# Two-layer masked graph attention on one core: the second layer's attended rows are split by GpSimd from an SBUF copy, with new orders of work

## The diff under test

For the second layer's four pairs, ScalarE copies the attended rows (scaled by 1/PLANE) from the PSUM bank to an fp32 tile in SBUF, and GpSimd makes ot_hi and then ot_lo from that tile. The bank's reader is now ScalarE's copy. The first layer's two pairs stay as they were. The orders of all engines and the places of the banks are new; some tasks lie one step later (up to seven graphs in flight), and the fill and drain lists are new with them.

```diff
+        ot_copied = {u: sem(f"ot_copied{u[0]}_{u[1]}") for u in VIA_POOL}
@@ bank_reader
             if name == "pv":
+                if tuple(at) in VIA_POOL:
+                    return ot_copied[tuple(at)], g + 1
                 return ot_lo_done[at[0]], pair_count(at[0], g, at[1])
@@ scalar
+            def copy_attended(layer, pair, g):
+                act.wait_ge(pv_done[layer], pair_count(layer, g, pair))
+                if g:
+                    act.wait_ge(ot_lo_done[layer], pair_count(layer, g - 1, pair))
+                nc.scalar.activation(ot_copy[layer, pair][:], bank_of("pv", layer, pair)[:, 0:NODES], ACT.Copy,
+                                     scale=1.0 / PLANE).then_inc(ot_copied[layer, pair], 1)
@@ gpsimd
+            def attended_hi(layer, pair, g):
+                pool.wait_ge(ot_copied[layer, pair], g + 1)
+                if g:
+                    pool.wait_ge(wo_done[layer], g)
+                nc.gpsimd.tensor_copy(ot_hi[layer][:, pair, :], ot_copy[layer, pair][:]).then_inc(ot_hi_done[layer], 1)
+
+            def attended_lo(layer, pair, g):
+                pool.wait_ge(ot_hi_done[layer], pair_count(layer, g, pair))
+                nc.gpsimd.tensor_tensor(ot_lo[layer][:, pair, :], ot_copy[layer, pair][:],
+                                        ot_hi[layer][:, pair, :].bitcast(f32), ALU.subtract).then_inc(ot_lo_done[layer], 1)
@@ orders
 PE_ORDER = (
-    ("xt", -1), ("scores", 1, 0, -3), ("proj", 1, 5, -3), ("proj", 1, 3, -3), ("scores", 1, 1, -3),
-    ("proj", 0, 1, -1), ("pv", 1, 1, -4), ("pv", 0, 0, -2), ("pv", 0, 1, -2), ("pv", 1, 2, -4),
-    ("scores", 1, 2, -3), ("wo", 0, -2), ("proj", 0, 0, -1), ("proj", 1, 4, -3), ("scores", 1, 3, -3),
-    ("pv", 1, 3, -4), ("proj", 0, 2, -1), ("ht", -2), ("scores", 0, 0, -1), ("wo", 1, -4), ("scores", 0, 1, -1),
-    ("proj", 1, 1, -2), ("proj", 1, 0, -2), ("proj", 1, 2, -2), ("pv", 1, 0, -3),
+    ("xt", -1), ("wo", 0, -3), ("pv", 1, 2, -5), ("scores", 1, 3, -4), ("proj", 0, 0, -2), ("proj", 0, 2, -2),
+    ("pv", 1, 3, -5), ("scores", 0, 0, -2), ("ht", -3), ("pv", 1, 0, -4), ("proj", 0, 1, -1), ("scores", 0, 1, -2),
+    ("proj", 1, 0, -3), ("proj", 1, 1, -3), ("proj", 1, 2, -3), ("proj", 1, 3, -3), ("scores", 1, 0, -3),
+    ("proj", 1, 4, -3), ("wo", 1, -5), ("proj", 1, 5, -3), ("scores", 1, 1, -3), ("pv", 0, 0, -2), ("pv", 1, 1, -4),
+    ("pv", 0, 1, -2), ("scores", 1, 2, -3),
 )
 POOL_ORDER = (
-    ("proj_hi", 1, 2, -3), ("proj_lo", 1, 2, -3), ("v3", 0, 2, -2), ("mask", 1, -2), ("proj_hi", 1, 3, -3),
-    ("proj_lo", 1, 3, -3), ("x1", -3), ("rstd", 1, -5), ("bias", 1, -4), ("mask", 0, -1), ("out", -5),
-    ("rstd", 0, -2), ("h", -2), ("bias", 0, -1), ("diag", -2), ("h_hi", -2), ("h_lo", -2), ("v2", 0, 2, -1),
+    ("rstd", 0, -3), ("h", -3), ("ot_hi", 1, 1, -5), ("ot_hi", 1, 2, -5), ("mask", 0, -2), ("h_hi", -3),
+    ("h_lo", -3), ("bias", 1, -4), ("ot_lo", 1, 1, -5), ("ot_lo", 1, 2, -5), ("v2", 0, 2, -2), ("mask", 1, -2),
+    ("ot_hi", 1, 3, -5), ("diag", -3), ("x1", -3), ("ot_lo", 1, 3, -5), ("proj_hi", 1, 3, -3), ("bias", 0, -1),
+    ("proj_lo", 1, 3, -3), ("v3", 0, 2, -2), ("proj_hi", 1, 2, -3), ("rstd", 1, -5), ("proj_lo", 1, 2, -3),
+    ("ot_hi", 1, 0, -4), ("out", -5), ("ot_lo", 1, 0, -4),
 )
-BANK = (0, 3, 1, 0, 3, 2, 1, 0, 1, 2, 1, 3, 0, 2, 3, 2, 3, 1, 2)
-E_BANK = (1, 0, 1, 0, 1, 0, 1, 0, 1, 0, 1, 0)
+BANK = (3, 2, 0, 0, 1, 2, 0, 3, 2, 0, 1, 3, 0, 2, 0, 1, 3, 2, 0)
+E_BANK = (0, 1, 0, 1, 0, 1, 0, 1, 0, 1, 0, 1)
...
```

More of the change, by code:

```diff
@@ L46 @@
+    ("p1", 1, 0, 0, -3),
 )
 DVE_ORDER = (
[L49 to L52, removed]
@@ L58 @@
[L58 to L62, removed]
+    ("scale", 1, 0, 1, -4), ("max", 1, 2, 0, -4), ("p2", 1, 0, 0, -4), ("max", 1, 2, 1, -4), ("y", 0, -3),
@@ new lines @@
+    ("p2", 1, 0, 1, -4), ("stats", 0, -3), ("recip", 1, 1, 0, -4), ("aggr", 0, -3), ("scale", 1, 1, 0, -4),
+    ("max", 1, 3, 0, -4), ("recip", 1, 1, 1, -4), ("scale", 1, 1, 1, -4), ("max", 1, 3, 1, -4),
+    ("proj_lo", 0, 0, -2), ("p2", 1, 1, 0, -4), ("xt_lo", -1), ("p2", 1, 1, 1, -4), ("recip", 1, 2, 0, -4),
+    ("scale", 1, 2, 0, -4), ("max", 0, 0, 0, -2), ("max", 0, 0, 1, -2), ("p2", 1, 2, 0, -4), ("proj_lo", 0, 2, -2),
+    ("recip", 0, 0, 0, -2), ("scale", 0, 0, 0, -2), ("max", 0, 1, 0, -2), ("recip", 0, 0, 1, -2),
@@ new lines @@
+    ("scale", 0, 0, 1, -2), ("p2", 0, 0, 0, -2), ("p2", 0, 0, 1, -2), ("proj_lo", 1, 0, -3), ("max", 0, 1, 1, -2),
+    ("recip", 1, 2, 1, -4), ("proj_lo", 1, 1, -3), ("scale", 1, 2, 1, -4), ("proj_lo", 0, 1, -1),
+    ("recip", 0, 1, 0, -2), ("scale", 0, 1, 0, -2), ("p2", 1, 2, 1, -4), ("p2", 0, 1, 0, -2), ("max", 1, 0, 0, -3),
+    ("recip", 0, 1, 1, -2), ("scale", 0, 1, 1, -2), ("max", 1, 0, 1, -3), ("proj_lo", 1, 4, -3),
+    ("p2", 0, 1, 1, -2), ("recip", 1, 3, 0, -4), ("y", 1, -5), ("scale", 1, 3, 0, -4), ("stats", 1, -5),
@@ L83 @@
+    ("turn", 1, 2, 0, -4), ("turn", 0, 0, 0, -2), ("load_adj", -1), ("turn", 0, 0, 1, -2), ("turn", 0, 1, 0, -2),
+    ("load_x", 0), ("turn", 1, 2, 1, -4), ("turn", 0, 1, 1, -2), ("turn", 1, 3, 0, -4), ("turn", 1, 3, 1, -4),
+)
+BANK = (3, 2, 0, 0, 1, 2, 0, 3, 2, 0, 1, 3, 0, 2, 0, 1, 3, 2, 0)
+E_BANK = (0, 1, 0, 1, 0, 1, 0, 1, 0, 1, 0, 1)
 PE_FILL = (
-    ("xt", 0), ("proj", 0, 0, 0), ("proj", 0, 1, 0), ("bound", 0), ("scores", 0, 0, 0), ("proj", 0, 2, 0),
-    ("scores", 0, 1, 0), ("xt", 1), ("proj", 0, 1, 1), ("pv", 0, 0, 0), ("proj", 0, 2, 1), ("proj", 0, 0, 1),
@@ L86 @@
[L86 to L99, removed]
+    ("xt", 0), ("proj", 0, 0, 0), ("proj", 0, 1, 0), ("bound", 0), ("xt", 1), ("scores", 0, 0, 0),
+    ("scores", 0, 1, 0), ("proj", 0, 2, 0), ("proj", 0, 1, 1), ("pv", 0, 0, 0), ("pv", 0, 1, 0), ("xt", 2),
@@ new lines @@
+    ("wo", 0, 0), ("proj", 0, 0, 1), ("proj", 0, 2, 1), ("scores", 0, 0, 1), ("ht", 0), ("scores", 0, 1, 1),
+    ("proj", 0, 1, 2), ("proj", 1, 0, 0), ("proj", 1, 1, 0), ("proj", 1, 2, 0), ("proj", 1, 3, 0),
+    ("scores", 1, 0, 0), ("proj", 1, 4, 0), ("proj", 1, 5, 0), ("scores", 1, 1, 0), ("pv", 0, 0, 1),
+    ("pv", 0, 1, 1), ("scores", 1, 2, 0), ("wo", 0, 1), ("xt", 3), ("scores", 1, 3, 0), ("proj", 0, 0, 2),
+    ("proj", 0, 2, 2), ("scores", 0, 0, 2), ("ht", 1), ("scores", 0, 1, 2), ("pv", 1, 0, 0), ("proj", 0, 1, 3),
@@ new lines @@
+    ("proj", 1, 1, 1), ("proj", 1, 0, 1), ("proj", 1, 4, 1), ("proj", 1, 2, 1), ("proj", 1, 5, 1),
[3 rows of a table added]
+    ("scores", 0, 1, 3), ("proj", 1, 0, 2), ("proj", 1, 1, 2), ("proj", 1, 2, 2), ("wo", 1, 0), ("scores", 1, 0, 2),
+    ("proj", 1, 5, 2), ("proj", 1, 3, 2), ("proj", 1, 4, 2), ("pv", 0, 0, 3), ("pv", 0, 1, 3), ("scores", 1, 1, 2),
+    ("pv", 1, 1, 1), ("pv", 1, 2, 1), ("wo", 0, 3), ("xt", 5), ("scores", 1, 2, 2), ("proj", 0, 0, 4),
+    ("proj", 0, 2, 4), ("scores", 1, 3, 2), ("pv", 1, 3, 1), ("ht", 3), ("scores", 0, 0, 4), ("pv", 1, 0, 2),
@@ L100 @@
+    ("proj", 0, 1, 5), ("proj", 1, 0, 3), ("scores", 0, 1, 4), ("proj", 1, 1, 3), ("proj", 1, 3, 3),
+    ("proj", 1, 4, 3), ("proj", 1, 2, 3), ("scores", 1, 0, 3), ("wo", 1, 1), ("proj", 1, 5, 3), ("scores", 1, 1, 3),
+    ("pv", 1, 1, 2), ("pv", 0, 0, 4), ("pv", 0, 1, 4), ("scores", 1, 2, 3),
 )
 PE_DRAIN = (
-    ("xt", -2), ("scores", 1, 0, -4), ("proj", 1, 5, -4), ("proj", 1, 3, -4), ("scores", 1, 1, -4),
[3 rows of a table removed]
-    ("proj", 1, 1, -3), ("proj", 1, 0, -3), ("proj", 1, 2, -3), ("pv", 1, 0, -4), ("scores", 1, 0, -3),
@@ L108 @@
[L108 to L112, removed]
@@ L118 @@
-    ("pv", 1, 2, -1), ("pv", 1, 3, -1), ("wo", 1, -1),
+    ("xt", -2), ("wo", 0, -4), ("pv", 1, 2, -6), ("scores", 1, 3, -5), ("proj", 0, 0, -3), ("proj", 0, 2, -3),
+    ("pv", 1, 3, -6), ("scores", 0, 0, -3), ("ht", -4), ("pv", 1, 0, -5), ("proj", 0, 1, -2), ("scores", 0, 1, -3),
+    ("proj", 1, 0, -4), ("proj", 1, 1, -4), ("proj", 1, 4, -4), ("proj", 1, 3, -4), ("scores", 1, 0, -4),
[3 rows of a table added]
+    ("proj", 0, 1, -1), ("scores", 0, 1, -2), ("proj", 1, 0, -3), ("proj", 1, 2, -3), ("proj", 1, 1, -3),
+    ("wo", 1, -5), ("scores", 1, 0, -3), ("proj", 1, 4, -3), ("proj", 1, 3, -3), ("pv", 0, 0, -2),
@@ new lines @@
+    ("scores", 1, 1, -3), ("proj", 1, 5, -3), ("pv", 1, 1, -4), ("pv", 0, 1, -2), ("scores", 1, 2, -3),
+    ("wo", 0, -2), ("pv", 1, 2, -4), ("scores", 1, 3, -3), ("proj", 0, 0, -1), ("pv", 1, 3, -4), ("proj", 0, 2, -1),
+    ("ht", -2), ("scores", 0, 0, -1), ("pv", 1, 0, -3), ("scores", 0, 1, -1), ("proj", 1, 0, -2),
+    ("proj", 1, 4, -2), ("proj", 1, 1, -2), ("wo", 1, -4), ("proj", 1, 2, -2), ("scores", 1, 0, -2),
+    ("pv", 0, 0, -1), ("proj", 1, 3, -2), ("pv", 1, 1, -3), ("pv", 0, 1, -1), ("scores", 1, 1, -2), ("wo", 0, -1),
@@ new lines @@
+    ("proj", 1, 5, -2), ("pv", 1, 2, -3), ("scores", 1, 2, -2), ("ht", -1), ("scores", 1, 3, -2), ("pv", 1, 3, -3),
+    ("pv", 1, 0, -2), ("proj", 1, 0, -1), ("proj", 1, 1, -1), ("proj", 1, 4, -1), ("proj", 1, 3, -1),
+    ("scores", 1, 0, -1), ("proj", 1, 2, -1), ("pv", 1, 1, -2), ("scores", 1, 1, -1), ("wo", 1, -3),
```

(58 more changed lines are left out.)

409 lines of the change are left out of this document (190 added, 219 removed), and 9 rows, old and new, of tables (PE_DRAIN, PE_FILL).

## The computation

```python
# layer 0: q, k, v = x @ Wq, x @ Wk, x @ Wv              (4 heads)
# layer 1: h = layernorm(x) * gamma + beta; qkv = h @ w_qkv.T  (8 heads)
scores = where(mask, einsum('bihd,bjhd->bhij', q, k) * SCALE, very_negative)
probs  = softmax(scores, axis=-1)
out    = einsum('bhij,bjhd->bihd', probs, v).reshape(bsz, nodes, INNER)
y      = out @ w_out + b_out
x      = layernorm(x + y)
# mask: adj for layer 0, adj | eye for layer 1
```

## Where the time went without the edit

| what | value |
|---|---|
| time, median of 3 runs | 1016.03 us (1014.68 to 1018.45) |
| the profiled execution's own time, its span | 1014.14 us, 1012.4 us |
| TensorE busy | 974.8 us (96%) |
| VectorE busy | 962.3 us (95%) |
| ScalarE busy | 925.5 us (91%) |
| GpSimd busy | 593.7 us (59%) |
| chain that ended last | TensorE 82%, VectorE 11%, ScalarE 3%, issue 3% |
| mean granted clock of TensorE | 0.989 |

### Its profile

One profiled execution on the slowest core, in us unless ns is written; L12 is line 12 of the kernel. 1 busy time (PEld: TensorE's weight loads), 2 busy tenths in 40 slices (PEclk: granted clock), 3 DMA queues, 4 the chain that ended last, 5 costly groups with the idle time before them and its releaser, 6 DMA issues.

```text
span 1012.4 us, 31048 instructions
## 1 busy us (share of the span) xinstructions
PE 974.8 (96%) x9622; PEld 868.2 (86%) x9622; DVE 962.3 (95%) x3859; ACT 925.5 (91%) x2884; POOL 593.7 (59%) x914
## 2 busy tenths in 40 slices
...
GB/s 192 79 70 102 160 108 126 124 124 125 144 121 125 121 122 129 134 140 110 132 123 125 121 150 110 131 122 126 126 134 131 114 128 129 119 119 126 119 103 94
DMA packets 435619, 124.99 MB, mean 123 GB/s; under 512 B 416512, under 2 KB 434688, under 8 KB 435456
## 3 DMA queue, kind: packets, MB, share of 16 engines
...
HBM read 13.90 MB, written 8.39 MB: 22 GB/s over the span
## 4 chain that ended last, share of the span: by engine, by line
PE 82%; DVE 11%; ACT 3%; issue 3%; DMA 0%; POOL 0%; POOLq 0%; DVEq 0%; ACTq 0%; SPq 0%
PE bank L619 19%; PE bank L620 15%; PE bank L621 15%; PE bank L634 15%; PE bank L658 15%; DVE probs L917 3%; DVE planes L939 3%; PE bank L710 3%; ACT bank L789 1%; ACT planes L800 1%; DVE ot_lo L946 1%; DVE x_in L955 1%; DVE bn L962 0%; PE bank L726 0%; DVE rsums L925 0%
## 5 line engine op out<-in xcount | busy, mean ns | idle before, releaser
L789 ACT ACTIVATE bank<-probs,negmax 128x256 f32<-128x256 f32 x768 | 369.9, 488 | 13.5 <-DVE negmax L917 6.4
L800 ACT ACTIVATE planes<-bank,scales 128x256 f16<-128x256 f32 x768 | 320.4, 478 | 31.4 <-DVE scales L932 30.3
L939 DVE SCALAR_TENSOR_TENSOR planes<-bank,scales,planes 128x256 f16<-128x256 f32 x768 | 331.1, 477 | 5.7 <-ACT planes L800 2.8
L917 DVE CUSTOM_DVE_ANT_0 probs<-bank,mask 128x256 f32<-128x256 f32 x768 | 289.0, 417 | 3.8 <-PE bank L634 2.7
L658 PE MATMUL bank<-turned,v 128*64 128x256 f16 x2816 | 177.4, 276 | 11.0 <-issue 6.2
L658 PEld LDWEIGHTS bank<-turned,v 128*64 128x64 f16 (+1 forms) x2816 | 146.5, 110 | 29.0 <-issue 16.0
L789 ACT ACTIVATION_READ_ACCUMULATOR bank<-probs,negmax 128x1 f32 x768 | 159.6, 208 | 0.0
L634 PE MATMUL bank<-k_hi,q_hi 64*128 64x256 f32 x768 | 128.4, 329 | 7.5 <-DVE negmax L917 5.8
L619 PE MATMUL bank<-xt_hi,w_hi_k 128*128 128x256 f32 x384 | 115.3, 300 | 3.1 <-DVE xt_lo L886 2.2
L619 PE MATMUL bank<-w_hi_o,ot_hi 128*128 128x256 f32 x384 | 115.3, 300 | 2.2 <-DVE ot_lo L946 1.9
L634 PEld LDWEIGHTS bank<-k_hi,q_hi 64*128 64x128 f32 x768 | 73.0, 184 | 45.2 <-issue 31.3
...
## 6 DMA issues: line engine op xcount, KB each, us to landing
...
```

Source lines behind the costliest of these rows:

```text
L789: e = nc.scalar.activation(e_bank(layer, pair, hh)[:, ic * NODES:(ic + 1) * NODES], probs[layer][pair % 2][:, hh, ic, :], ACT.Exp, bias=ne ...
L800: a = nc.scalar.activation(planes[layer][pair % 2][:, hh, ic, 0, :], e_bank(layer, pair, hh)[:, ic * NODES:(ic + 1) * NODES], ACT.Copy, sc ...
L917: m = nc.vector.tensor_tensor_reduce(out=probs[layer][pair % 2][:, hh, ic, :], in0=s_ps[hh][:, ic * NODES:(ic + 1) * NODES], in1=mask[laye ...
L939: o = nc.vector.scalar_tensor_tensor(planes[layer][i][:, hh, ic, 1, :], e_bank(layer, pair, hh)[:, ic * NODES:(ic + 1) * NODES], scales[la ...
```

## Measured

The edit cost 1.4% of the run time.

The changed kernel takes 1029.57 us (median of 6 runs, 1028.44 to 1033.11), the kernel before 1015.36 us on the same chips: 1.4% slower, ratio 1.014 with a 95% interval of 1.0119 to 1.0161. The profiled execution of the changed kernel has a span of 1028.0 us, against 1012.4 us before, so 15.6 us more.

What follows compares the result with a forecast made beforehand. The prediction took TensorE to bound the steady stretch. From 1016 us it took 1 us off there and 4 us at the end, and added 1 us for the last pair's longer way: 1012 us, range 998 to 1021.

Steps and rivals of the forecast that it cites:

- TensorE sets the pace in the steady stretch, and its products stay the same: Steady stretch: TensorE, busy 299.72 of 300 us, sets the pace; its products stay the same and only their order changes.
- 1 us of gain: Steady stretch: a fifth of 5 x 0.2 us a graph was taken as the gain, 1 us in all.
- five changes from scores to full-width products a graph in both orders: TensorE's steady order: such changes come five times a graph before and after, so counted as the order's own cost.
- The strongest way to the other side: GpSimd's conversion behind long operations holds ScalarE's copy and a bank: 0.3 us a graph, 1026 us; slower overall 0.14.
- VectorE relieved, GpSimd loaded: Second layer's split: VectorE loses 1.6 us a graph; GpSimd gains 3.8 us, from some 18 to some 22 of 30.
- 4 us back at the end, 1 us for the longer way: End: of three graphs' subtractions, 5 us, perhaps 4 are saved; the last pair's extra engine costs about 1 us.
- one extra handover: Last pair at the end: one more engine, 0.31 + 0.65 - 0.41 and a handover, about 1 us.

## Review

### Why the prediction was wrong

The prediction was 1012 us in a range of 998 to 1021; the kernel takes 1029.6 us.

- **The main cause.** The new order of the DMA issues puts the 256 KB load of x and another turn (a transposing DMA) right ahead of the turn that TensorE's layer 0 product of the second pair needs next. In about half of the repeated steps this turn lands up to 1.5 us too late, and the mean step grows from 29.99 to 30.34 us, 8.4 us in 24 steps. With the load alone moved two issues back the kernel took 1020.0 us in place of 1029.6 and its mean step was 29.95 us; with the other turn moved ahead instead, 1020.4 us. In the kernel before, the load moved ahead of that turn (with a fourth buffer for x) raised the mean step to 30.38 us and the time from 1016.6 to 1024.7 us. That this order costs the 8 to 10 us is shown in both directions. The remaining 4 us against the kernel before are not explained by it.
- **"TensorE sets the pace in the steady stretch, and its products stay the same": right, and not enough.** The shortest steps take 29.75 us, 0.14 us less than before. The step that failed was to price the stretch at 1 us of gain with the order taken as neutral; it lost 8.4 us. The order of the DMA issues changed too, and the prediction left it out. In the kernel before, the turn landed 3.1 us after VectorE had the data ready and TensorE began its product at 3.38 us, so that some 0.2 us of delay in that transfer was enough to lengthen the step. The count of "five changes from scores to full-width products a graph in both orders" does not hold for the new one either: its list has three, the other scores being followed by two groups of transposes and a product of probabilities and values. No run tells what that is worth.
- **The strongest way to the other side: near in size by coincidence, wrong in mechanism.** It said that GpSimd, working in order, would hold ScalarE's copies and with them a bank, and that 0.3 us of wait a graph, with the gain at the end lost, gives 1026 us. The mean step did grow by 0.35 us, but moving one load, with the split left on GpSimd, took that away (29.95 us). With the split alone moved to GpSimd, and the old orders, the step was 30.15 us and many steps 29.87 us, while TensorE did not wait for GpSimd in them; three of its steps had a late turn too, without the load near it.
- **VectorE relieved, GpSimd loaded: right.** VectorE went from 296.04 to 288.87 of 300 us, GpSimd from 180.47 to 217.19. GpSimd's two operations take 0.40 and 0.74 us a pair, 1.14 where 0.96 had been set down. VectorE's 1.6 us a graph bought nothing that shows: with the split alone moved, a step without a wait took 29.87 us against 29.89.
- **"4 us back at the end, 1 us for the longer way": wrong.** The two terms came to 3 us of gain. What lies outside the steps grew by 7.2 us instead, from 292.6 to 299.8. Most of that is at the start, which the prediction had put at nothing: the layer 0 product of graph 6 began 5.0 us later than before, and in the first 50 us the granted clock was 0.83 against 0.93. Behind the last graph's layer 0 some 3 us were lost. Ahead of the last output product GpSimd has all four pairs and a normalisation in a row, 5.7 us, where one extra handover had been counted. But with the last graph's pairs given back to ScalarE and VectorE the kernel took 1018.0 us against 1020.0, with overlapping intervals (its runs fell in two groups, 1015.3 to 1016.7 and 1019.3 to 1021.3 us), and the trace of a run of the upper group was no shorter there. Moving the split alone to GpSimd made the part outside the steps 14 us longer, with first and last lists not made for it. How the new lists, GpSimd's part and the clock share these 7 us was not isolated.

Why the turn is late in some steps only is not shown; what coincides with it is in the trace of the changed kernel. A packet of 16 KB on the instruction queue begins about every 12.3 us, 2.5 in a step, and takes 0.9 to 1.5 us. Four issues stand in a row: a turn, the load, a turn, and the last turn, for which TensorE waits. In the steps without a delay TensorE begins its product 4.0 to 4.2 us after VectorE's end; "late" is what it begins behind 4.0 us. Of the 21 steps with g from 7 to 27, in seven (7, 12, 14, 16, 18, 20, 22) such a packet began 3.7 to 4.7 us after the first of the four issues, behind the load; in all seven SyncE's issue of the last turn took 1.9 to 3.1 us and TensorE was 0.7 to 1.5 us late. No other step had a packet there, and their issues took 1.25 to 1.3 us. In three more (8, 23, 27) it came at 0.6 to 0.8 us, the last turn was issued 1.1 to 1.3 us later than elsewhere, and TensorE was 0.5 to 1.0 us late. In 9 and 24 it came at 6.1 and 5.95 us, while the last turn ran, and TensorE was 1.2 and 1.0 us late. Those are the 12 late steps. The other nine had no delay, though in 11 and 26 a packet came at 5.8 and 5.9 us. A reading that fits is that the one engine with the packet holds its share of the earlier transfers, and with it the last turn, and that with less queued ahead it catches up in the slack; but a packet near the turn alone does not decide it. The Trainium skill (DMA: Bandwidth & Descriptors, "Queues, rings and completion order") says that a DMA's semaphore increment lands only after every earlier write from the same DMA engine, across its queues. By that rule one engine that is behind holds the completion of a transfer spread over all of them. Steps 9 and 24, where the turn landed 4.9 and 4.7 us after its issue in place of 3.2, fit it; as the trace does not name a packet's engine, steps 11 and 26, with 3.2 and 3.45 us, speak neither for nor against. No run here took the instruction packets away.
